# Cross-attention and ternary-weight FFN on one core: where the output scales are waited for, and when GpSimd looks at and casts raw weights

## The edit

The wait for the last layer's scales (`s3_loaded`) moves from VectorE's program ahead of tile 0 to the first `scale_out` of tile 0. GpSimd looks at chunks 8 and 9 instead of 19 and 21, once VectorE has made x2 of tile 0; ScalarE takes 16 looks instead of 15, VectorE 4 instead of 5. GpSimd's casts are released in steps by VectorE's splits, and those of H2 and W3 start only when both `normalise` of tile 1 are done. In the general path, which these data do not take, the reload of raw weights is divided in two.

```diff
--- before.py
+++ after.py
@@ -232,9 +232,9 @@
         chunks = [(src[:, k:k + CH // W.shape[2], :], raw[:, k:k + CH // W.shape[2], :], W[:, k:k + CH // W.shape[2], :])
                   for src, raw, W in big for k in range(0, W.shape[1], CH // W.shape[2])]
         assert len(chunks) == CHUNKS
-        on_act = [0, 1, 2, 3, 4, 5, 8, 9, 10, 11, 12, 13, 14, 15, 16]
-        on_dve = [6, 7, 17, 18, 20]
-        on_pool = [19, 21]
+        on_act = [0, 1, 2, 3, 4, 5, 10, 11, 12, 13, 14, 15, 16, 17, 20, 21]
+        on_dve = [6, 7, 18, 19]
+        on_pool = [8, 9]
 
         def wait_x(engine, a):
 
@@ -356,10 +356,13 @@
             with sp.If(all_exact):
                 sp.sem_inc(raw_loaded, 80)
             with sp.Else():
-                sp.wait_ge(chunk_cast, CHUNKS)
+                sp.wait_ge(chunk_cast, EARLY + KH)
                 sp.wait_ge(up_done, at("up_done", 0, 4))
                 sp.wait_ge(raw_loaded, 32)
-                for src, raw, _ in big:
+                for src, raw, _ in big[:3]:
+                    sp.dma_start(raw[:], src).then_inc(raw_loaded, 16)
+                sp.wait_ge(chunk_cast, CHUNKS)
+                for src, raw, _ in big[3:]:
                     sp.dma_start(raw[:], src).then_inc(raw_loaded, 16)
             load_mask_col(2)
             tile(0, 1, 3)
@@ -579,6 +582,8 @@
                 W, hi, lo = ((H1, H1_raw), hAh, hAl) if q < 8 else ((H2, H2_raw), hBh, hBl)
                 if half == 0 and q in (4, 8) and isinstance(f, int) and f == 0:
                     pe.wait_ge(chunk_cast, EARLY + (q // 4) * KH)
+                    if q == 8 and general:
+                        pe.wait_ge(raw_loaded, 112)
                 if half == 0 and q == 4:
                     pe.wait_ge(sil_ready, at("sil_ready", f, KH))
                 elif half == 0 and q == 5:
@@ -692,12 +697,12 @@
                 with pe.If(all_exact):
                     tiles(False)
                 with pe.Else():
-                    pe.wait_ge(raw_loaded, 112)
+                    pe.wait_ge(raw_loaded, 80)
                     tiles(True)
             with pe.Else():
                 pe.wait_ge(raw_loaded, 32)
                 first_gates(True)
-                pe.wait_ge(raw_loaded, 112)
+                pe.wait_ge(raw_loaded, 80)
                 tiles(True)
 
 
@@ -792,13 +797,11 @@
                 for q in range(4):
                     silu(f, q)
                     if first:
-                        look(on_act[6 + q:7 + q])
-                if first:
-                    look(on_act[10:12])
+                        look((on_act[6:7], on_act[7:9], on_act[9:10], on_act[10:13])[q])
                 if n is not None:
                     copy_xnT(n)
                 if first:
-                    look(on_act[12:15])
+                    look(on_act[13:16])
                 if a is not None:
                     exps(a, 0)
                     exps(a, 1)
@@ -1026,6 +1029,8 @@
 
             def scale_out(f, j):
                 dve.wait_ge(out_done, at("out_done", f, j + 1))
+                if j == 0 and isinstance(f, int) and f == 0:
+                    dve.wait_ge(s3_loaded, 16)
                 dve.wait_ge(stored[j], at("stored", f - 1, 16))
                 V.tensor_tensor(y[:, j, :], F[j][:, 0, :], s3_bc[:], ALU.mult).then_inc(scaled[j], 1)
 
@@ -1148,7 +1153,6 @@
             mask_bias(1)
             look(on_dve[1])
             dve.wait_ge(scales_loaded, 16)
-            dve.wait_ge(s3_loaded, 16)
             tile(0, 1, 2, 3)
             with dve.Fori(1, TILES - 3) as i:
                 tile(i, i + 1, i + 2, i + 3)
@@ -1229,17 +1233,27 @@
             inverse_std1(1)
             inverse_std2_0(0)
             inverse_std2_0(1)
-            inverse_std1(2)
+            pool.wait_ge(x2_ready, at("x2_ready", 0, 2))
             for n in on_pool:
                 look(n)
-            pool.wait_ge(h_ready, at("h_ready", 0, 3))
-            for n in range(EARLY, EARLY + 6):
+            pool.wait_ge(h_ready, at("h_ready", 0, 1))
+            cast(EARLY)
+            inverse_std1(2)
+            cast(EARLY + 1)
+            pool.wait_ge(h_ready, at("h_ready", 0, 2))
+            for n in range(EARLY + 2, EARLY + 4):
                 cast(n)
-            sum_low_bits(1)
-            for n in range(EARLY + 6, EARLY + KH):
+            pool.wait_ge(h_ready, at("h_ready", 0, 4))
+            for n in range(EARLY + 4, EARLY + KH):
                 cast(n)
             add_bias(1)
-            for n in range(EARLY + KH, CHUNKS):
+            sum_low_bits(1)
+            pool.wait_ge(probs_ready, at("probs_ready", 1, 2))
+            for n in range(EARLY + KH, CHUNKS - 2):
+                if n % 2 == 0:
+                    pool.wait_ge(h_ready, at("h_ready", 0, 5 + (n - EARLY - KH) // 2))
+                cast(n)
+            for n in range(CHUNKS - 2, CHUNKS):
                 cast(n)
             tile(1, 2, 3)
             with pool.Fori(2, TILES - 2) as a:
```

## What the kernel has to compute

```python
# x [32,128,256], ctx [32,128,512], mask [32,128], all float32
x = x + xattn(ctx, layernorm(x), mask)     # 8 heads of 32: q from x, k and v from ctx,
                                           # softmax(q k / sqrt(32)) v, then out projection
def tlin(x, w, s): return einsum('bsi,oi->bso', x, w) * s   # w in {-1, 0, 1}
def ffn(x):
    h = silu(tlin(x, w1, s1)) * tlin(x, w2, s2)   # 256 -> 1024
    h = gelu(tlin(h, h1, hs1))                    # 1024 -> 1024
    h = gelu(tlin(h, h2, hs2))                    # 1024 -> 1024
    return tlin(h, w3, s3)                        # 1024 -> 256
x = x + ffn(layernorm(x))
```

## Baseline

| | before |
|---|---|
| median of 3 runs | 978.92 us (977.43 to 979.86) |
| profiled execution, its own time | 977.45 us |
| span of its trace | 975.7 us |
| PE busy | 930.3 us (95%) |
| VectorE (DVE) busy | 605.8 us (62%) |
| ScalarE (ACT) busy | 389.5 us (40%) |
| GpSimd (POOL) busy | 75.5 us (8%) |
| mean of a split's high part, L1022 (hAh) | 436 ns |
| mean of a split's low part, L1024 (hAl) | 710 ns |

### One profiled run, no edit

One profiled execution on the slowest core, in us unless ns is written; L12 is line 12 of the kernel. 1 busy time (PEld: TensorE's weight loads), 2 busy tenths in 40 slices (PEclk: granted clock), 3 DMA queues, 4 the chain that ended last, 5 costly groups with the idle time before them and its releaser, 6 DMA issues.

```text
span 975.7 us, 20755 instructions
## 1 busy us (share of the span) xinstructions
PE 930.3 (95%) x7716; PEld 884.4 (91%) x7716; DVE 605.8 (62%) x1149; ACT 389.5 (40%) x1073; POOL 75.5 (8%) x101
## 2 busy tenths in 40 slices
PE   7667899999999999999999999999999999999998
PEld 6557799999999999999999999999999999998898
DVE  4499284664847567484756748475684847557352
ACT  5454153343524335353433525344252534425221
POOL 3045000001000010100001010000101000000000
PEclk9879799999999999999999999999999999999999
DMA  8902103030120303012030201303021030202000
GB/s 322 357 1 85 41 13 114 23 113 11 59 75 11 113 22 108 16 58 76 11 113 22 94 29 40 95 11 113 22 91 32 21 113 11 86 12 74 14 12 13
DMA packets 51435, 64.51 MB, mean 66 GB/s; under 512 B 6736, under 2 KB 43984, under 8 KB 51408
## 3 DMA queue, kind: packets, MB, share of 16 engines
q1 hardware_dynamic: 51408, 64.15, 19.9%
HBM read 44.21 MB, written 19.92 MB: 66 GB/s over the span
## 4 chain that ended last, share of the span: by engine, by line
PE 76%; DVE 8%; issue 5%; DMA 2%; DVEq 1%; SPq 1%; ACT 0%; ACTq 0%
PE F L538 49%; PE F L614 6%; PE G L522 6%; PE G L538 6%; PE G L425 5%; DVE g L1003 2%; DVE mx L918 2%; PE S L440 2%; PE G L505 2%; DMA p_dram<-pb 1%; DVE hAh L1022 1%; DVE kT L881 1%; PE G L530 1%; SPq L295 1%; DMA pr<-p_dram 1%
## 5 line engine op out<-in xcount | busy, mean ns | idle before, releaser
L538 PE MATMUL F<-hAh,H 128*128 128x256 f32 x1024 | 244.8, 284 | 2.9 <-DVE hAl L1024 2.8
L723 ACT ACTIVATE g<-F,scols 128x256 f32<-128x256 f32 x256 | 107.3, 470 | 346.6 <-PE F L538 338.2
L538 PE MATMUL F<-hBh,H 128*128 128x256 f32 x1024 | 244.8, 284 | 0.8 <-DVE hBl L1024 0.8
L538 PE MATMUL F<-hAl,H 128*128 128x256 f32 x1024 | 241.4, 280 | 0.0
L538 PE MATMUL F<-hBl,H 128*128 128x256 f32 x1024 | 240.6, 278 | 0.0
L538 PEld LDWEIGHTS F<-hAh,H 128*128 128x128 f32 x1024 | 193.1, 189 | 4.6 <-DVE hAl L1024 3.6
L538 PEld LDWEIGHTS F<-hAl,H 128*128 128x128 f32 x1024 | 194.1, 190 | 0.4
L538 PEld LDWEIGHTS F<-hBh,H 128*128 128x128 f32 x1024 | 193.1, 189 | 1.4 <-DVE hBl L1024 1.0
L538 PEld LDWEIGHTS F<-hBl,H 128*128 128x128 f32 x1024 | 192.0, 188 | 0.4
L1022 DVE CAST hAh<-g 128x512 fp32r<-128x512 f32 x128 | 55.9, 436 | 93.5 <-ACT g L723 92.4
L743 ACT ACTIVATE pr<-pr,nmx 128x128 f32<-128x128 f32 x256 | 99.0, 387 | 23.0 <-DVE nmx L922 22.8
(11 more groups left out here) (136 smaller groups left out, 1475.7 us busy)
## 6 DMA issues: line engine op xcount, KB each, us to landing
p_dram<-pb SPq DMA_DIRECT2D x30, 512.0 KB, 3.5
pr<-p_dram SPq DMA_DIRECT2D x120, 128.0 KB, 2.5
H_raw<-h SPq DMA_DIRECT2D x16, 512.0 KB, 12.0
cT<-ctx_t SPq DMA_DIRECT2D x15, 512.0 KB, 3.3
out<-y SPq DMA_DIRECT2D x32, 128.0 KB, 1.7
x_in<-x_t SPq DMA_DIRECT2D x15, 256.0 KB, 2.7
W_raw<-w SPq DMA_DIRECT2D x6, 512.0 KB, 8.4
mrow<-mask_row SPq DMA_DIRECT2D x15, 128.0 KB, 3.3
```

The lines of the kernel that those rows point to most:

```text
L538: return mm(bank, W[0][:, k, cols], part[:, k, :], start=first, stop=last)
L723: fn(g[:, q % 2, m, :], F[q % 2][:, m, :], ACT.Gelu, scale=scols[:, col:col + 1]).then_inc(gelu_ready, 1)
```

## Expected

TensorE is nearly full after about 110 us, so only tile 0's VectorE chain to tile 1's `attend` can pay: 11.2 + 12.3 + 3.0 = 26.5 us, against about 2, gives 24.5 less, 954.4 us, range 950 to 961.

## Timing with the edit

The edit saved 2.2% of the run time.

The changed kernel took 958.01 us (median of 4 runs, 956.59 to 958.35) against 978.70 us before (977.43 to 979.86): a ratio of 0.9783, 95% interval 0.9769 to 0.9797, so 20.7 us are gone. The profiled execution took 958.27 us; its span is 956.5 us.

The account below looks back on a forecast made before the run.

Parts of the forecast that it names:

- First stall: VectorE ahead of tile 0's first copy: 11.16 us idle, waiting for s3, would go; VectorE goes on at about 39 us.
- 2 us of losses: Estimate set against the gain: earlier looks delay tile 0's mask operation, early casts touch the second split, TensorE has work left.
- Second stall: First `normalise` on VectorE, held out by GpSimd's back-to-back casts: 13.50 us would become 1.23, so 12.27 us go.
- The step that failed: In tile 0's VectorE chain up to tile 1's `attend`, the first `normalise`'s 12.27 us were counted in full.
- Splits: 3.0 us too long: Splits during GpSimd's two looks took 1.98 and 2.21 us, not 0.44 and 0.71; moving the looks saves 3.0 us.
- Casts in pairs hide behind the matmuls: H2's casts, in pairs of 2 us between the first hidden layer's splits, should hide behind its matmuls.
- The slower outcome: Cast pairs lock out splits, second hidden layer waits, ScalarE's looks delay activations: some 22 us plus clock, about 982 us; chance 0.02.

## Review

### Why the prediction was right in sign and place and 4 us too large

**Main cause.** Two stalls of VectorE in the first tile, one after the other, were taken away: its wait for the last layer's output scales, 11.16 us idle ahead of tile 0, and the lock-out of tile 1's first softmax multiply by GpSimd's casts, 13.50 us for an operation that takes 1.23. With the wait for the output scales moved alone, the kernel took 966.9 us against 980.1 on the same chip, and tile 1's residual came 11.7 us earlier in the trace; with everything but that move it took 966.6 us, and the residual came 8.8 us earlier; with both it came 20.4 us earlier, and the median fell by 20.7 us, from 978.7 to 958.0. In the traces the two parts add up to the whole; by the medians they come to 13.3 and 13.6 us, more than the whole, and why is not shown.

**First stall: 11.16 us of idle time ahead of tile 0 would go.** Right, a little too large. Tile 0 starts at 39.52 instead of 49.76 us, 10.24 less. GpSimd's looks, now at 34.5 to 38.5 us, hold up the small mask operation ahead of it: 1.41 us, where the kernel before took 0.28. With the scales' wait moved alone and the looks left later it took 0.28 again, and tile 0 began at 38.90. The prediction had named that hold-up in its 2 us of losses.

**Second stall: the first softmax multiply, 13.50 us, would take 1.23, and 12.27 us would go.** The mechanism was right and is shown both ways. With the scales' wait moved alone and the casts left where they were, the multiply still took 13.49 us. With the casts let loose again in the changed kernel it took 9.03 us and ended 1.07 us after the last cast; the residual came only 3.0 us later, as the waits for ScalarE told below then hid behind the multiply and the stores were shorter. The Trainium skill, "SBUF — State Buffer", section "SBUF: two separate sides", says that a GpSimd operation that reads that on-chip memory and a VectorE operation with two inputs in it exclude each other by a lock, held for the whole instruction, rather than share. The multiply has two such inputs and the casts read there, and the trace agrees on the exclusion: 13.50 us beside the casts, 1.23 without. But the multiply was held out through the whole string of casts, not through one of them of about 1 us; there the measurement decides.

**The step that failed: that these 12.27 us come off the chain in full.** Behind the multiply stood ScalarE, hidden. It began tile 1's exponentials at 58.71 us only, because three looks at weight chunks (55.48 to 58.7 us) come first in its program; VectorE then waited 0.96 us for the exponentials and 2.48 us for ScalarE to make the masked values after them, out of the buffer that VectorE fills next. So 3.4 us were given back at once. The trace of the kernel before had shown it: ScalarE was done with that buffer at 78.54 us, 10.08 us before VectorE, held at the multiply, came to fill it.

```profile
77.65 0.89 ACT L752 ACTIVATE v<-vb,mcol 128x256 f32<-128x256 f32 x2
```

```profile
88.62 0.68 DVE L897 TENSOR_TENSOR vb<-G,bv_bc 128x512 f32<-128x512 f32 x1
```

With the three looks moved into ScalarE's idle time ahead of them the exponentials' table load began at 55.04 us, the second wait turned to one of 1.38 us for TensorE, and the kernel took 954.6 us against 980.1 (ratio 0.9743; the change itself 0.9783 and, measured again, 0.9774). Part of that gain is of shorter stores, 6.8 us together against 8.3. The prediction had looked whether the chunks land in time for ScalarE's looks; it had not looked at what stands behind them in ScalarE's order.

**A term that was missing: the turn through memory, +2.0 us.** After the softmax the probabilities are stored to memory and loaded back transposed for `attend`. From the end of the first block transpose to the second half of `attend` this took 14.48 us instead of 12.44. The two stores took 3.59 and 4.72 us instead of 2.93 and 3.34, because the load of tile 3's context was now queued 1.5 us ahead of the first store (67.49 and 69.03 us) and not 11.5 us (78.96 and 90.47). Before the change the chain of waits had:

```profile
90.47 2.93 DMA p_dram<-pb
...
95.60 3.34 DMA p_dram<-pb
```

With that load put behind the turn the stores took 2.93 and 3.46 us, against 3.77 and 4.27 in the changed kernel on the same chip; the residual came 3.6 us earlier, while the times, 953.6 and 956.6 us, have overlapping intervals. The Trainium skill, "DMA: Bandwidth & Descriptors", section "Issuing engines are not separate DMA queues", says that transfers started by the scalar, sync or gpsimd engine run on the same 16 DMA engines and interleave. Load and store are both started by SyncE here, and the trace agrees for the first store, 3.59 us with the load just ahead of it and 2.93 without. Why the second store was longer as well, after the load should have been done, is not shown.

**The clock, for which the forecast had no term.** TensorE stood idle for 3.00 us ahead of the second half of `attend`, and the granted clock was 0.72 on average from 84 to 90 us, a mixture of the two levels 1.2 and 2.4 GHz; the output projection of the attention took 5.34 us. In the run with the loads behind the turn the idle time was 0.80 us, the clock 1.00 from 80 to 90 us, and the projection took 3.65 us. Before the change TensorE had stood idle for 4.15 us, the clock was 0.60 from 102.9 to 110 us, and the projection took 5.93. So `attend` and this projection gave 1.0 us.

**Splits: 3.0 us too long, gone.** Nearly: the second split took 4.19 us before and 1.91 after, 2.3 us less; an early cast now holds up its first half (1.22 us). **Two things with no term in the forecast** nearly cancel, by chance: VectorE has one look fewer to take (1.1 us), and TensorE's value projection of tile 1, which waits for the gated products behind these splits, took 6.60 instead of 5.53 us, so that VectorE waited 1.90 us for it. After idle stretches of 1.77 and 1.65 us the granted clock was 0.50, the lower level, in the first 4 us of it (48 to 52 us); before the change it was 0.50 in the first 2.6 us (60.4 to 63 us) and 0.80 behind.

**Casts in pairs hide behind the matmuls:** right. Splits of the first hidden layer were lengthened from 1.1 to at most 2.1 us, but TensorE ran that layer without an idle stretch until the wait for `attend`. The slower outcome, in which the casts of H2 hold up the second hidden layer, did not come: they were done at about 84.1 us, while the output projection ran until 89.5. Its 982 us were 976.4 by the casts and looks counted, and some 5.6 for the clock, for which it gave no row.

In sum: of 26.5 us named 24.8 came (10.2, 12.3 and 2.3), so the 2 us taken off for these terms were about right. Then 3.4 us were lost to ScalarE and 2.0 to the turn, and 1.0 was won on TensorE: 20.4 us in the trace, against 24.5 forecast.

### What to carry to other kernels

When a long stall is removed, the gain ends at the engine that came second: before counting the whole stall, write down when everything else that the next operations wait for is ready (here the buffer that ScalarE was done with at 78.5 us, filled again only at 88.6 us behind the long multiply, which would have capped the gain at about 10 us from rows of the trace before). A large load that is queued just ahead of a round trip through memory on the critical path can lengthen that trip (the two stores took 8.0 us with the load 1.5 us ahead and 6.4 with it behind); queue it behind. A background engine that can hold out the critical one can be released in small steps by the critical engine's progress, at moments when a collision hides behind other work: here the casts, held back and released in pairs, lengthened splits by up to 1.0 us without TensorE falling idle, while casts let loose held a multiply on the critical path for 9.03 us. That was worth 3.0 us in the trace; by the times, 958.0 and 961.2 us with overlapping intervals, it is not shown.

### What the runs showed of the hardware

A lock-out is not always of one GpSimd operation. The multiply of 128x1024 waited for the whole string of casts in all three kernels in which it met them (13.50, 13.49 and 9.03 us, each ending about 1.1 us after the last cast), although the casts are instructions of 1 us each. A split's subtraction of 128x512 that met casts in the kernel before took 1.41 us at 64.50 us instead of 0.69, which fits its getting in when the first cast, begun at 64.20 us, was done, while GpSimd cast on until 70.7 us. VectorE's next operation, the value bias of 128x512 with one of its two inputs in the accumulators that TensorE writes, took its usual 0.69 us at 66.03 us in the midst of these casts. What decides between the cases was not tried.
